# Routed experts behind attention: a separate order for the last images, shared last roots, packed late flags, a table in two parts

**Profiler page.** How to read it: one execution, slowest core, us unless ns; L and a number is a source line. 1 busy time by engine, 2 the same in 40 slices (tenths; PEclk the granted TensorE clock), 3 DMA queues, 4 the chain that set the end, 5 groups by cost and what they waited for, 6 DMA issues and landing times.

```text
span 720.4 us, 13755 instructions
## 1 busy us (share of the span) xinstructions
PE 613.9 (85%) x3884; PEld 545.1 (76%) x3884; DVE 462.2 (64%) x1500; ACT 319.6 (44%) x625; POOL 217.6 (30%) x193
## 2 busy tenths in 40 slices
PE   6664589999989985328999999999999999999982
PEld 3553478888878864317999999999999899999972
DVE  1788869999998775514655655655655655655650
ACT  1634578887776532103333433433433433433430
POOL 5230222324555564630212212222122221221221
PEclk9875689999999986559999999999999999999996
DMA  9480679879897862241247383643825628422211
GB/s 272 140 330 21 238 287 350 303 286 310 310 317 263 341 253 61 80 122 24 41 103 245 46 300 57 213 132 61 286 45 163 186 44 269 85 39 46 31 16 15
DMA packets 50517, 121.23 MB, mean 168 GB/s; under 512 B 7564, under 2 KB 39184, under 8 KB 44304
## 3 DMA queue, kind: packets, MB, share of 16 engines
q1 hardware_dynamic: 30704, 98.62, 37.8%
q0 software_dynamic: 11136, 14.00, 11.5%
q10 hardware_dynamic: 8608, 7.73, 4.1%
HBM read 68.22 MB, written 52.11 MB: 167 GB/s over the span
## 4 chain that ended last, share of the span: by engine, by line
PE 65%; DVE 17%; issue 5%; ACT 4%; DMA 4%; SPq 2%; another core or an unknown queue 1%; DVEq 0%; POOL 0%; ACTq 0%; POOLq 0%
PE ps L847 44%; PE ps L874 6%; DMA wset<-in_ew 3%; PE ps L684 2%; DVE wset L1111 2%; PE ps L741 2%; PE ps L674 2%; PE ps L840 2%; PE ps L771 1%; PE ps L730 1%; DVE bst L992 1%; PE ps L762 1%; DVE stt L1022 1%; ACT wset L480 1%; PE ps L778 1%
## 5 line engine op out<-in xcount | busy, mean ns | idle before, releaser
L464 POOL DMA_INDIRECT out<-ys,xr x56 | 86.7, 1548 | 308.8 <-DVE ys L1381 235.0
L847 PE MATMUL ps<-wset,hTh 128*128 x896 | 162.5, 282 | 3.5 <-DVE hTl L1349 3.5
L847 PEld LDWEIGHTS ps<-wset,hTh 128*128 128x128 f32 x896 | 141.1, 189 | 10.1 <-issue 5.7
L847 PE MATMUL ps<-wset,xrTh 128*128 x448 | 147.1, 410 | 0.0
L640 ACT ACTIVATE hb<-hb 128x512 f32<-128x512 f32 x112 | 70.3, 633 | 134.4 <-DVE hb L1370 134.4
L847 PE MATMUL ps<-wset,hTl 128*128 x448 | 126.1, 281 | 0.0
L646 ACT CAST hTh<-ps 128x512 fp32r<-128x512 f32 x112 | 60.3, 590 | 98.4 <-PE ps L874 97.9
L1376 DVE TENSOR_TENSOR yb<-ps,bset 128x256 f32<-128x256 f32 x56 | 23.8, 425 | 123.6 <-PE ps L847 123.6
L847 PEld LDWEIGHTS ps<-wset,xrTh 128*128 128x128 f32 x448 | 81.0, 191 | 15.7
L847 PE MATMUL ps<-wset,xrTl 128*128 x224 | 89.2, 398 | 0.0
L1370 DVE TENSOR_TENSOR hb<-ps,bset 128x512 f32<-128x512 f32 x112 | 75.5, 685 | 18.5 <-PE ps L847 18.5
(11 more groups left out here) (189 smaller groups left out, 963.8 us busy)
## 6 DMA issues: line engine op xcount, KB each, us to landing
split_weights<-wset SPq DMA_DIRECT2D x16, 2048.0 KB
wset<-split_weights SPq DMA_DIRECT2D x32, 1024.0 KB
wset<-in_ew SPq DMA_DIRECT2D x16, 1024.0 KB, 11.1
xr<-rows_by_expert ACTq DMA_DIRECT2D x56, 132.5 KB, 2.2
bset<-in_eb SPq DMA_DIRECT2D x8, 640.0 KB
img<-in_x SPq DMA_DIRECT2D x8, 392.0 KB, 6.5
out<-img SPq DMA_DIRECT2D x16, 196.0 KB
rows_by_expert<-padrow SPq DMA_DIRECT2D x9, 132.5 KB
```

Of the source, the lines that this page charges most:

```text
L464: pool.indirect_dma_start(out, bass.IndirectOffsetOnAxis(xr[:, r % XR, C + E:ROW].bitcast(U32), 0), ys[:, r % YS, :], None, compute_op=ALU ...
L847: last = pe.matmul(dst, rows_k[:, k * 128:(k + 1) * 128], wset[:, bass.ds(column(k) + rest, width)], start=(k == 0 and n == 0), stop=(k == ...
```

**Timings so far.**

| what | value |
|---|---|
| median of 3 runs | 717.31 us (716.01 to 720.59) |
| profiled execution's own time | 722.2 us |
| its span in the trace | 720.4 us |
| TensorE busy | 613.9 us (85%) |
| VectorE busy | 462.2 us (64%) |
| ScalarE busy | 319.6 us (44%) |
| GpSimd busy | 217.6 us (30%) |
| chain of waits, by engine | TensorE 65%, VectorE 17%, issue 5%, ScalarE 4%, DMA 4% |
| chain of waits, largest line | expert products (L847) 44% |
| 260 to 280 us | TensorE busy 15.42 of 20, granted clock 0.66 |
| 280 to 290 us | TensorE busy 2.90 of 10, granted clock 0.54 |
| 300 to 320 us | TensorE busy 0.69 of 20, granted clock 0.50 |
| 400 to 700 us | TensorE busy 299.42 of 300, granted clock 1.00 |

**Computes.**

```python
x = conv_block(x)                          # 1x1, 3x3, 1x1, batch norms, relu
t = to_tokens(x)                           # 16 images x 196 tokens x 256
t = t + attn(layernorm(t), w_qkv, w_out, b_out)
# attn: q softmax over dim, k softmax over tokens, context = k^T v per head, out = q context, @ w_out
f = layernorm(t)
probs = softmax(f @ gate_w + gate_b)       # 8 experts
top_p, top_i = top_k(probs, 2)
top_w = top_p / (sum(top_p) + 1e-9)
for e in range(8):
    h = gelu(f @ w1[e] + b1[e])            # 256 -> 1024
    out = out + comb[:, e] * (h @ w2[e] + b2[e])
t = t + out
```

**Patch.** The first 18 slots keep their order. Behind them each engine gets an order written out by hand: the context of the last image is multiplied into another bank of PSUM (the bank of q), its projected output into the bank of k, and the projections of the last but one into the bank of the turn. VectorE scales the last image's context ahead of the roots of image 13, and computes one chain of roots for images 14 and 15. Route sums have two buffers. The counts behind which a tile is not late are those of six pairs in place of seven. The late flag and the column of two tiles are packed in one number, so that ScalarE reads two numbers for the first four tiles; rows of pairs 2, 3, 6 and 7 are waited for only by a late tile or the fifth. Two padding addresses are packed in one number in the same way, and the rest of the table (`schedule_table`) is made after VectorE has handled the first tile.

```diff
-            for n in range(SLOTS_A):
+            for n in range(TAIL):
...
+            # TensorE
+            G = B // 2 - 1
+            out_out(LAST - 2)
+            route_rank(G - 3)
+            norm2_logits(LAST - 4)
+            soft_kT(LAST)
+            ctx_ctx(LAST - 1)
+            ctx_proj(LAST - 1)
+            ctx_ctx(LAST)
+            norm2_xT(LAST - 3)
+            out_out(LAST - 1)
+            ctx_proj(LAST)
+            norm2_logits(LAST - 3)
+            out_out(LAST)
+            route_rank(G - 2)
+            wait_for(pe, "route", "vec", "run", G - 2)
+            wait_for(pe, "soft", "act", "v", LAST)
+            pe.matmul(psV[:, E:2 * E], ones[:, :], run[:, (G - 1) % 2, :], start=True, stop=True)
+            norm2_xT(LAST - 2)
+            norm2_logits(LAST - 2)
+            norm2_xT(LAST - 1)
+            norm2_xT(LAST)
+            norm2_logits(LAST - 1)
+            norm2_logits(LAST)
+            route_rank(G - 1)
+            wait_for(pe, "route", "vec", "run", G)
+            pe.matmul(psV[:, 0:E], ones[:, :], run[:, (G + 1) % 2, :], start=True, stop=True).then_inc(s_cntp, 1)
+            route_rank(G)
...
+            # VectorE, behind image 13's stats
+            stats("norm2", 1, LAST - 2, n + 1)
+            ctx_ctx(LAST)
+            beside(route_top(G - 2), inverse_roots(n + 1, 1, 2))
+            drain(chains[1])
+            out_add(LAST - 1)
+            wait_for(dve, "out", "vec", "add", LAST - 1)
+            stats("norm2", 1, LAST - 1, n + 2)
+            out_add(LAST)
+            wait_for(dve, "out", "vec", "add", LAST)
+            stats("norm2", 0, LAST, n + 2)
+            beside(inverse_roots(n + 2, 0, 2), route_slots(G - 2))
+            drain(chains[1])
+            drain(route_choose(G - 1))
+            drain(route_top(G - 1))
+            drain(route_choose(G))
+            beside(route_top(G), route_slots(G - 1))
+            drain(chains[1])
+            beside(route_slots(G), tile_table())
+            drain(chains[1])
...
             act.wait_ge(s_tab, TAB_ROWS)
-            for a in range(RING // 2 - 1):
-                act.wait_ge(s_rows[a], 128 * len(range(a, B // 2, RING // 2)))
+            for a in range(2):
+                act.wait_ge(s_rows[a], 256)
+            soon_two = [act.value_load(sooni[0:1, n:n + 1], min_val=0, max_val=(1 << 16) - 1) for n in range(SOON // 2)]
...
             def load_rows(i, r):
-                column = act.value_load(tbi[0:1, 1, bass.ds(i, 1)], min_val=0, max_val=NONE)
                 if i < SOON:
-                    last, ends = (act.value_load(latei[0:1, k, i:i + 1], min_val=m, max_val=16 * E + m)
-                                  for k, m in enumerate((128, 16)))
-                    act.wait_ge(s_rows[RING // 2 - 1], last)
-                    act.wait_ge(s_ends, ends)
+                    one = soon_two[i // 2] >> (8 * (i % 2))
+                    column, more = one & 127, one & 128
+                    for a in range(2, RING // 2):
+                        act.wait_ge(s_rows[a], more + 128)
+                    act.wait_ge(s_ends, more + 16)
+                else:
+                    column = act.value_load(tbi[0:1, 1, bass.ds(i, 1)], min_val=0, max_val=NONE)
...
-            for e in range(E):
-                at = sp.value_load(pad_at[0:1, e:e + 1], min_val=0, max_val=128 * (NONE - 1))
-                sp.dma_start(norm_rows[bass.ds(at, 128), :], padrow[:, :]).then_inc(s_ends, 16)
+            for n in range(E // 2):
+                two = sp.value_load(pad_at[0:1, n:n + 1], min_val=0, max_val=TOKENS + 4096 * TOKENS)
+                for e, count in ((2 * n, two & 4095), (2 * n + 1, two >> 12)):
+                    sp.dma_start(norm_rows[bass.ds(count + e * 128 * COLS, 128), :], padrow[:, :]).then_inc(s_ends, 16)
...
                 if not st or m < SLOTS:
                     turned(m, p, now)
+                if m == 0:
+                    drain(schedule_table())
```

More of the change, by code:

```diff
@@ L64 @@
     "out": {"vec": ["add"], "pe": ["out"]},
-    "norm2": {"vec": ["stat0", "stat1", "agg0", "agg1"], "act": ["norm0", "norm1", "xT"], "pe": ["xT", "logits"]},
+    "norm2": {"vec": ["stat0", "stat1", "agg0", "agg1"], "act": ["norm0", "norm1"], "pe": ["xT"]},
+    "gate": {"act": ["xT"], "pe": ["logits"]},
     "root": {"vec": ["eps", "seed", "guess"] + [f"newton{k}{m}" for k in range(3) for m in range(3)] + ["shift"]},
     "route": {"vec": ["bias", "max", "sub", "sum", "top0", "top1", "top2", "top3", "at0", "at1", "at2", "at3",
-                      "atf", "den", "den2", "ones", "denr", "both", "count", "comb", "run", "scale",
-                      "pos", "prods", "sums", "slots"],
+                      "atf", "den", "den2", "ones", "denr", "both", "count", "comb", "run", "scale"],
               "act": ["exp"], "pe": ["rank"]},
+    "place": {"vec": ["pos", "prods", "sums", "slots"]},
 }
@@ L74 @@
 SLOTS_A = B + 9
+TAIL = B + 2
+LAST = B - 1
 RING = 8
@@ L77 @@
 SOON = 4
+ONES, BOTH = (2, 9), (4, 11)
 def after(stage, engine, name, i):
@@ L437, in send_rows @@
                     pool.wait_ge(s_tok, g + 1)
-                    wait_for(pool, "route", "vec", "slots", g)
+                    wait_for(pool, "place", "vec", "slots", g)
                 for h in range(2):
@@ L543, in norm_norm, with norm2_norm @@
                 normalise("norm", 0, i, n, [xh[:, i % 2, j, :] for j in range(2)])
-            def norm2_norm(i, n):
+            def norm2_norm(i, n, which=1):
                 if i >= RING:
@@ L548, in norm2_norm @@
                     act.wait_ge(s_rows[g % (RING // 2)], 128 * (g // (RING // 2) + 1))
-                normalise("norm2", 1, i, n, [rows[:, i % RING, j, 0:C] for j in range(2)])
+                normalise("norm2", which, i, n, [rows[:, i % RING, j, 0:C] for j in range(2)])
             def norm_xT(i):
@@ L716, in norm_xT @@
                 if i > ROUTE_LAG and i % 2:
-                    wait_for(pe, "route", "vec", "pos", (i - ROUTE_LAG) // 2)
+                    wait_for(pe, "place", "vec", "pos", (i - ROUTE_LAG) // 2)
                 for k in range(2):
@@ L758, in ctx_ctx @@
                 wait_for(pe, "soft", "pool", "q", i)
-                wait_for(pe, "out", "vec", "add", i - 1)
+                bank = psC
+                if i < LAST:
+                    wait_for(pe, "out", "vec", "add", i - 1)
+                else:
+                    bank = psQ
+                    wait_for(pe, "soft", "vec", "qsub", i)
                 for h in range(2):
                     for j in range(2):
-                        last = pe.matmul(psC[:, h * 128:(h + 1) * 128], ekt[:, p, j, h * 128:(h + 1) * 128],
+                        last = pe.matmul(bank[:, h * 128:(h + 1) * 128], ekt[:, p, j, h * 128:(h + 1) * 128],
                                          qn[:, p, j * C + h * 128:j * C + (h + 1) * 128], start=(j == 0), stop=(j == 1))
@@ L768, in ctx_proj @@
                 wait_for(pe, "ctx", "vec", "ctx1", i)
-                wait_for(pe, "soft", "act", "kT", min(i + 1, B - 1))
+                bank = psE
+                if i != LAST - 1:
+                    wait_for(pe, "soft", "act", "kT", min(i + 1, LAST))
+                else:
+                    bank = psT
+                    wait_for(pe, "in", "act", "keep", LAST)
                 for h in range(2):
-                    last = pe.matmul(psE[:, h * C:(h + 1) * C], cT[:, p, h, :], wo[:, h, :], start=True, stop=True)
+                    last = pe.matmul(bank[:, h * C:(h + 1) * C], cT[:, p, h, :], wo[:, h, :], start=True, stop=True)
                 last.then_inc(S["ctx"]["pe"], 1)
@@ L775, in out_out @@
                 wait_for(pe, "ctx", "act", "proj", i)
+                bank = psC
+                if i == LAST:
+                    bank = psK
+                    wait_for(pe, "soft", "act", "kexp1", i)
                 for j in range(2):
                     for h in range(2):
-                        last = pe.matmul(psC[0:HALF, j * C:(j + 1) * C], vT[:, i % 3, h, j * HALF:(j + 1) * HALF],
+                        last = pe.matmul(bank[0:HALF, j * C:(j + 1) * C], vT[:, i % 3, h, j * HALF:(j + 1) * HALF],
                                          pr[:, i % 2, h, :], start=(h == 0), stop=(h == 1))
@@ L783, in norm2_xT @@
                 wait_for(pe, "norm2", "act", "norm1", i)
-                wait_for(pe, "norm2", "act", "xT", i - 1)
+                bank = psL
+                if i < LAST:
+                    wait_for(pe, "gate", "act", "xT", i - 1)
+                else:
+                    bank = psT
+                    wait_for(pe, "ctx", "act", "proj", LAST - 1)
                 if i % 2 == 0:
@@ L789, in norm2_xT @@
                     for j in range(2):
-                        last = pe.transpose(psL[:, k * HW + j * HALF:k * HW + (j + 1) * HALF],
+                        last = pe.transpose(bank[:, k * HW + j * HALF:k * HW + (j + 1) * HALF],
```

(67 more changed lines are left out.)

82 lines of the change are left out of this document (55 added, 27 removed).

**Estimate beforehand.** TensorE was taken as the bound from the first expert tile on; that tile starting 8 to 9 us sooner, a gain reaching the end nearly whole, gave 708.5 us, between 702 and 714.5.

**Outcome.** New time over old: 0.9958, so close to no change.

The changed kernel takes 716.87 us, median of 20 runs (714.53 to 720.03), beside 720.51 us of the kernel before, measured again in 20 runs (716.01 to 723.54). The ratio is 0.9958, with a 95% interval of 0.9942 to 0.9974: faster, by about 3 us. The 717.31 us that the prediction started from, the median of three runs, lay at the low end of the twenty.

A forecast was written before the change was run, and what follows sets the result against it.

The forecast's parts named there:

- position step: VectorE's step giving the last pair its rows, at 299.65 us before the change, should come near 292.
- The bound behind the first tile: From the first expert tile on, TensorE is the bound, so a microsecond gained there reaches the end nearly whole.
- The end of attention: Last image's residual add near 275 us, 3 us sooner; one shared root chain leaves about 4.5 of those 10 us.
- the term behind them: Behind the shared root chain, normalising and turning two images at once gives back 1.5 us.
- The sends of the last pair but one: GpSimd's serial row sends: this pair can start only some 4 us sooner, so all sends end near 310 us.
- The slow instructions: ScalarE slow while sends and paddings overlap; fewer reads and waits put loads near 299, 305, 311, first tile 8-9 us sooner.
- The case it named for 5 us: ScalarE's slow stretch still holds the first loads to the end of the sends; first tile only 5 us sooner.
- The rival for no gain: One of the first three tiles, marked late, waits for all sends and paddings, near 318; time stays at 715 us.

**Why the prediction was wrong.**

The prediction was 708.5 us, 8.8 us below the 717.31 us it started from. Measured were 716.87 us beside 720.51, a ratio of 0.9958: 0.42%, about 3 us. The direction was right, the size was three times too large.

**The cause of the measured outcome.** The first expert tile, and with it the end, started 4.5 us sooner, not the 8 to 9 us forecast. ScalarE copies it only behind its first three row loads, and the third of these was put at 311 us and came at 315.23. Of the missing 4.2 us, 3.0 were lost ahead of the position step (the step of VectorE that gives the last pair of images its rows; put at 292, measured 295.01), 0.7 between it and the first load, and 0.5 between the first and the third load. Behind the position step the change gained nothing: the fewer reads brought the first load 1.3 us nearer to it, and the three loads then took 12.6 us in place of 11.2.

What makes the loads slow is GpSimd's serial indirect sends of rows, and SyncE's writes of padding with them. This was shown by taking the sends away for 3.2 us: with idle work on GpSimd ahead of the last pair's sends and nothing else changed, the loads took 2.4 us, the first product came at 306.45 in place of 316.97 and the kernel took 710.38 us, ratio 0.9839. With the same idle work ahead of the sends two pairs earlier, the loads took 12.3 us and the kernel 719.2 us (ratio 1.0018), so neither the added work nor a later end of the sends is what helps. With the paddings held back until all rows are sent, the first two loads were quick by their packets (1.6 us apart), and the third still came 4.6 us behind them. Both take part, and the sends alone are enough to hold the third load. By which mechanism, no run here shows; nor was a run made that tells whether the recording of the trace has a part in it.

**The bound behind the first tile: right.** The prediction said that a microsecond at the first tile reaches the end nearly whole. From the first product to the end of the span it was 398.9 us in both kernels.

**The end of attention: right up to the roots; the term behind them failed.** The last image's residual add was put near 275 us and came at 274.93, and the root chain that images 14 and 15 share ended 9 us sooner. (The 3 us at the add had no working, so the match shows little: the last image's context came 6.8 us sooner, and the add was then held by VectorE's own steps for the two images ahead, until 274.9.) The failed term is the next one: normalising and turning two images at once was to give back 1.5 us. It gave back 4.1: from the end of the roots to the step that takes the last gate logits it was 9.2 us, before 5.1. So the position step came 4.6 us sooner and not 7.7. (The prediction's own terms add up to 292.65, which it called near 292.) The sends of the last pair but one, put 4 us sooner, began 1.9 us sooner.

2.9 of these 9.2 us are a late signal: TensorE's records of the logits end at 285.6, VectorE went on at 288.53, while GpSimd was sending the rows of images 10 and 11; in the kernel before, the last logits fell between two runs of sends, and VectorE's step followed their records by 0.08 us. When those sends were put 2.7 us later, this signal came 0.8 us behind its record, and the next one 3.4 us behind its own. Two more late signals fall into or just behind runs of sends: that of the last image's projection (records' end 269.2, ScalarE's next step 272.03) and, in the kernel before, that of its context (269.18 and 271.93), which the prediction put down to the root chain alone. That the sends delay the signals is supported by this and not settled: the idle work moved other steps too, and one signal of TensorE in the kernel before came 0.03 us behind its record (290.46), 9.4 us into a run of sends. The Trainium skill, "Perfetto Trace Analysis", section "Per-instruction lifecycle: what the profiler-reported window actually captures", says that TensorE's end times in a trace are estimated from the size of the instruction, so a record's end is no proof that the signal is out. This trace has both cases: the end that it gives and the engine that waited for it differ by 2.9 us here and by 0.04 us at 295.01.

**The slow instructions: seen, but the term built on them failed.** The prediction read the gaps between the loads as slow instructions while sends and paddings overlap, and that held. It expected that two packed reads in place of nine, and one wait fewer, would set the loads to 299, 305 and 311 us. They came at 302.68, 310.24 and 315.23. The 12 us from first to third were about right (12.6), but as a gain over the kernel before they were none, since there it took 11.2. Fewer reads don't help much where register steps, waits and DMA issues are slow, too, at about 0.7 us a step. With the old reads and the old wait for the rows of images 12 and 13 put back, the kernel took 719.1 us, ratio 0.9982, so they may carry about half of the gain, at the edge of what these runs can tell from nothing.

**The case it named for 5 us** (the slow stretch holds the loads to the end of the sends) is nearest to what came: the start moved by 4.5 us in the profile, and the third load went out 2.7 us behind the end of the last send. It was thought the less likely one. The trace of before had a sign of it, since its third load followed the second by 2.4 us once the last rows had been sent. But the agreement in size is partly luck, as most of the shortfall arose ahead of the position step.

**The rival for no gain** (a tile marked late waits for all paddings) did not occur: the third load went out before the last padding was issued, and with the last pair's sends held back it went out (304.18) before the first of them (304.58).

**What to carry to other kernels.**

When a step is brought forward, look at what else runs at its new time: a wait or a chain of small DMA issues that is moved into a run of indirect sends can take as much longer as was gained. Before shortening a chain of issues, find what makes each step slow; here 3 us of idle work between two runs of sends was worth more than the whole change (710.38 us). And let no first use of data stand behind later loads in an engine's order: with ScalarE's copy of the first tile ahead of the second and third load the same kernel took 713.31 us, ratio 0.9891. The start then hung on the same fault on another engine, as TensorE turns the second tile ahead of the first product.

**What the runs showed of the hardware.**

- While GpSimd issues indirect DMAs back to back (0.96 us each, 1.26 us apart), steps of ScalarE's and SyncE's sequencers, register arithmetic among them, are recorded 0.7 us apart, singly or a few at once, where ScalarE's were 0.07 us apart ahead of its first load. By their first packets ScalarE's first three loads took 12.5 us with SyncE issuing too, 6.2 without, and 2.4 in a pause of the sends. The Trainium skill, "DMA: Bandwidth & Descriptors", section "Issuing engines are not separate DMA queues", says that the sequencer's time to initiate a DMA is usually small relative to the DMA itself; here it wasn't, as a load of the changed kernel took 2.4 to 3.2 us from issue to landing, and the loads were 5.6 to 6.9 us apart.
- In such a stretch the record of a DMA's issue can stand behind the DMA's own first packet: with the copy of the first tile ahead of the second load, the load's packets start at 310.82 and its issue is recorded at 312.50. Elsewhere the packets follow the record by 0.85 to 1.45 us.
- The slowness doesn't start with the first send. In three kernels (the changed one, and with idle work ahead of the last pair's sends or of those of images 10 and 11) the run of sends began at 292.43, 291.58 and 295.03 us, and the paddings' gaps grew to 2.8 us from 298.07, 297.20 and 300.58 on, 5.6 us later each time. Part of this sameness is the program's, whose first padding stands 4.4 to 4.9 us behind the run's first send in all three. With idle work ahead of the sends of images 12 and 13 the first padding stood 2.7 us behind it (run from 293.70), and the gaps stayed at 0.6 and 1.2 us up to the padding of 298.85, 5.2 us into the run. The steps were quick again 2.3 to 2.6 us behind the end of the last send (312.58 and 315.20 in the changed kernel). What fills up in these 5.6 us, no run here shows.
- VectorE's and ScalarE's waits for TensorE's matmuls ended 2.7 to 3.4 us behind their records' ends in or just behind such a stretch (288.53, 290.04 and 272.03 us in the changed kernel, 271.93 before, 292.65 with the sends of images 10 and 11 put 2.7 us later), and 0.04 us behind them 2.6 us into a run of sends (294.97 and 295.01 us). Not every wait so far into a run is late: one ended 0.03 us behind its record, 9.4 us into a run (290.46 us, before).
